# The end of an attention and quantised linear layer kernel: linear layer of batch 6 one group earlier, last rounding on VectorE alone, ten extra matmuls in front of the last transposes

## The chip, the cores and the metric

One core of a Trainium2 chip. The metric is the device time of one execution in microseconds (us), lower is better; several executions are timed and the median is given. One more execution was recorded by the hardware profiler, and all rows below come from it. Engines are named as the profile names them: PE is TensorE's matrix unit (PEld its weight loads), DVE is VectorE, ACT is ScalarE, POOL is GpSimd, SP is SyncE, which here only issues transfers.

## The reference

Eight batches of 512 rows and 128 columns go through an attention with 16 heads of 8 columns, a layer norm, a linear layer whose input is rounded to a 6-bit format in blocks of 32, and a second layer norm.

```python
scores = jnp.einsum('bhqd,bhkd->bhqk', q, k) * scale      # causal softmax behind it
y = jnp.einsum('bhqk,bhkd->bhqd', att, v)
x = _layernorm(x + y @ Wc)
scales = max(max(abs(block)) / 7.5, eps)                  # of each block of 32
q = nearest_on_grid(blocks / scales)                      # the grid of a 6-bit float
x = _layernorm(x + (q * scales) @ wd.T + bias)
```

The rounding to the grid is written in the kernel as two roundings by a large constant, one that falls to the even and one to the odd side (c_even, c_odd are these constants times the power of two of the element); the smaller of the two results is the value: r = (t_q + c) - c for both, then their minimum, then times the block's scale, which gives xq.

## The kernel before

The program of each engine is written out by hand, with semaphores between engines and also inside one. The work is a software pipeline over steps b = -1 to 8. A step has four groups g of four heads, a group has 11 slots s, and n = 4b + g counts the groups. In a slot TensorE computes query scores of group n + 2 (for the row maximum), key scores of group n (bank sk_ps), and the weighted values of group n - 1 (into o_ps, in slots 0, 2, 3, 5 and 6). ACT makes probs from each key score by exp, POOL clears the part above the diagonal (the affine_selects on probs), VectorE takes the maxima.

All else goes through one PSUM bank, misc. The table misc_uses says in which group and slot which use has it: projections, the transpose oT of o_sb, yT and the output projection attn of batch b - 1, then the transpose xqT of the rounded input and the linear layer ffn, both of batch b - 2, in slots 1 and 3 of group 0. A use waits until the use before it in the table has been taken from the bank (use_before), so the order of the table is an order of waits. The consumer of each use stands at a slot of its own engine, in that engine's order: xqT is copied by ACT, ffn is added to x1b by VectorE (r2), oT is divided by the softmax sums by VectorE (divide_by_sums, which writes y). A batch's rounding is done in groups 2 and 3 of step b: VectorE makes t_q, the power of two, c_even and c_odd, in group 3 POOL does the two steps of r_odd and VectorE those of r_even, then VectorE takes the minimum (t_q) and POOL the product xq.

Step 8 has only the weighted values of the last group (n - 1 = 31), and besides the oT of the last heads, the linear layer of batch 6 and its layer norm. Behind the steps stands a passage for batch 7 alone, which has no other work beside it: yT, attn, r1, statistics, rstd on POOL, x1, scales, t_q, rounding, xq, xqT, linear layer, r2, statistics, rstd, out_sb and the store. It is cut into two halves h of 256 columns, so that one engine works on half 1 while the next has half 0. In it POOL does r_odd of half 0 and VectorE all else of the rounding, and last_statistics takes bn_stats and bn_aggr of both halves after both sums.

## Time and profile before

| | |
|---|---|
| median of 3 runs | 437.08 us (436.16 to 444.05) |
| profiled execution | 435.49 us, its span 434.0 |
| TensorE busy | 368.8 us (85%) |
| VectorE busy | 332.1 us (77%) |
| ACT busy | 245.9 us (57%) |
| POOL busy | 226.7 us (52%) |
| TensorE's mean granted clock | 0.933 of full speed |

The span is the time between the first and the last instruction that the profiler recorded. Busy times are sums over the whole span, in which stages with different limits follow each other; the last 20 us, behind the last group, are a stage of their own. The granted clock is a share of 2.4 GHz and has two levels here, 1.0 and 0.5.

### The profile page before, as it was taken

Reading aid. Unit: us, or ns where it says so; the run is one execution under the profiler, and the core shown is the slowest. Engines: PE = TensorE matmul, PEld = TensorE weight load, DVE = VectorE, ACT = ScalarE, POOL = GpSimd, SP = SyncE. Lnnn points to the kernel's source line nnn. Section 1 sums busy time; section 2 is a strip of 40 time slices with the busy share of each in tenths; the row PEclk is TensorE's granted clock in tenths of the full one; section 3 lists DMA queues with packets and bytes.
Section 4 is the critical chain, followed back from the end, with each engine's and each line's share of the span. In section 5 each row is a group of like instructions: output and inputs, shape, how many; then the busy total and the mean of one; then the engine's idle time right before and its main releaser. Section 6 shows DMA issues by size and latency. Waiting matters only on the chain.

```text
span 434.0 us, 9079 instructions
## 1 busy us (share of the span) xinstructions
PE 368.8 (85%) x3317; PEld 200.3 (46%) x3371; DVE 332.1 (77%) x559; ACT 245.9 (57%) x469; POOL 226.7 (52%) x397
## 2 busy tenths in 40 slices
PE   7726996999898999899799998998989898998602
PEld 5413453545454555455355544454545454553402
DVE  8925774567798869987597789877997689776484
ACT  1220264776576667667475766666766675678300
POOL 9600133543468637764476455853676427548552
PEclk9865598999999999999899999999999999999965
DMA  8178147413742375326441564137512640001000
GB/s 246 34 174 201 70 103 175 93 52 87 182 99 51 75 167 117 87 59 142 95 103 48 144 154 98 51 83 172 113 54 70 150 102 25 3 3 52 2 24 24
DMA packets 31708, 41.06 MB, mean 95 GB/s; under 512 B 4128, under 2 KB 28064, under 8 KB 29504
## 3 DMA queue, kind: packets, MB, share of 16 engines
q1 hardware_dynamic: 30832, 39.69, 38.0%
q10 hardware_dynamic: 832, 0.79, 0.8%
q8 instruction: 27, 0.44, 0.5%
q14 instruction: 17, 0.14, 0.1%
HBM read 25.40 MB, written 14.68 MB: 92 GB/s over the span
## 4 chain that ended last, share of the span: by engine, by line
PE 58%; DVE 15%; DMA 10%; POOL 8%; issue 5%; ACT 3%; ACTq 0%; SPq 0%; POOLq 0%; DVEq 0%
PE o_ps L609 16%; PE sq_ps L558 14%; PE sk_ps L583 12%; DMA q_stack<-maxT 7%; DVE neg_max L865 5%; PE sq_ps L562 4%; PE misc L500 2%; POOL r_odd L1229 2%; ACT probs L763 2%; PE misc L532 2%; PE misc L523 2%; DMA k_rows<-e_parts 2%; PE misc L512 1%; DVE t_q L968 1%; POOL r_odd L1225 1%
## 5 line engine op out<-in xcount | busy, mean ns | idle before, releaser
L763 ACT ACTIVATE probs<-sk_ps 128x512 f32<-128x512 f32 x320 | 185.6, 596 | 102.6 <-PE sk_ps L583 87.2
L865 DVE TENSOR_REDUCE neg_max<-sq_ps 128x2 f32<-128x1024 f32 (+2 forms) x192 | 195.8, 1039 | 59.4 <-PE sq_ps L562 59.2
L558 PE MATMUL sq_ps<-k_stack,q_stack 72*128 72x512 bf16 (+3 forms) x512 | 120.5, 316 | 18.2 <-DVE neg_max L865 8.6
L583 PE MATMUL sk_ps<-q_stack,k_stack 128*128 128x128 bf16 (+3 forms) x479 | 107.1, 299 | 13.4 <-DMA q_stack<-maxT 10.9
L609 PE MATMUL o_ps<-probs,v_aug 128*32 128x256 f32 (+1 forms) x1536 | 103.0, 356 | 4.2 <-issue 2.3
L1157 POOL TENSOR_SCALAR_AFFINE_SELECT probs<-probs 128x512 f32<-128x512 f32 x64 | 41.2, 644 | 84.1 <-ACT probs L763 84.1
L558 PEld LDWEIGHTS sq_ps<-k_stack,q_stack 72*128 72x128 bf16 x512 | 47.7, 101 | 80.1 <-issue 35.4
L562 PE MATMUL sq_ps<-neg_mask,ident_bf 128*128 128x128 bf16 (+2 forms) x331 | 81.2, 245 | 0.0
L583 PEld LDWEIGHTS sk_ps<-q_stack,k_stack 128*128 128x128 bf16 x512 | 43.8, 98 | 51.6 <-issue 17.8
L609 PEld LDWEIGHTS o_ps<-probs,v_aug 128*32 128x32 f32 x1536 | 32.5, 109 | 40.1 <-issue 32.1
L1117 POOL TENSOR_SCALAR max_parts<-neg_max 128x16 bf16<-128x16 f32 x32 | 6.5, 204 | 70.2 <-DVE neg_max L865 69.9
L562 PEld LDWEIGHTS sq_ps<-neg_mask,ident_bf 128*128 128x128 bf16 x352 | 35.8, 102 | 4.2 <-issue 2.3
L1166 POOL TENSOR_SCALAR_AFFINE_SELECT probs<-probs 128x512 f32<-128x512 f32 x32 | 23.5, 734 | 0.2 <-issue 0.2
L719 ACT ACTIVATE maxT<-misc 48x128 bf16<-48x128 bf16 x32 | 8.6, 270 | 21.7 <-PE misc L508 17.6
L1170 POOL TENSOR_SCALAR_AFFINE_SELECT probs<-probs 128x512 f32<-128x512 f32 x32 | 20.7, 647 | 0.0
L500 PE MATMUL misc<-xT,w_cer 128*128 128x512 f32 x36 | 19.7, 628 | 0.0
L727 ACT ACTIVATE out_sb<-r,shift,rstd 128x128 f32<-128x128 f32 x28 | 13.4, 489 | 9.2 <-POOL shift L1193 9.2
L1124 POOL TENSOR_TENSOR rstd<-var_eps,neg_half 128x4 f32<-128x4 f32 x14 | 14.2, 1017 | 1.2
L928 DVE TENSOR_SCALAR x<-r,mean_var,rstd 128x128 f32<-128x128 f32 x28 | 12.9, 521 | 0.0
L895 DVE TENSOR_TENSOR r<-misc,x1b 128x512 f32<-128x512 f32 x7 | 4.8, 691 | 10.4 <-PE misc L532 10.4
L1121 POOL TENSOR_SCALAR var_eps<-mean_var 128x4 f32<-128x4 f32 x14 | 2.8, 198 | 18.5 <-DVE mean_var L793 18.0
L788 DVE BATCH_NORM_STATS2 stats<-r 128x6 f32<-128x128 f32 x56 | 12.1, 279 | 0.3
(153 smaller groups left out, 426.5 us busy)
## 6 DMA issues: line engine op xcount, KB each, us to landing
k_stack<-k_rows SPq DMA_DIRECT2D x15, 576.0 KB
q_stack<-q_rows SPq DMA_DIRECT2D x45, 192.0 KB
k_rows<-c_parts SPq DMA_DIRECT2D x24, 192.0 KB, 3.3
k_rows<-e_parts SPq DMA_DIRECT2D x21, 192.0 KB, 3.1
xT<-in_xT_dram SPq DMA_DIRECT2D x8, 256.0 KB, 3.3
x_res<-in_x_dram SPq DMA_DIRECT2D x8, 256.0 KB, 3.0
out_dram<-out_sb SPq DMA_DIRECT2D x7, 256.0 KB, 3.7
probs<-in_downT_dram SPq DMA_DIRECT2D x3, 512.0 KB, 5.1
```

Source lines behind the costliest of these rows:

```text
L500: mm = pe.matmul(misc[:], w_cer[:, kind, :], xT[par][:], start=True, stop=True)
L558: pe.matmul(bank[:, i * width:(i + 1) * width], q[0:STACK, h, qb * P:(qb + 1) * P], k[0:STACK, h, 0:width], start=(i == 0), stop=False, sk ...
L562: mm = pe.matmul(diag, ident_bf[:], neg_mask[:, 0:nh, :], start=False, stop=True, skip_group_check=True)
L583: mm = pe.matmul(ps_t[:, col:col + T - kb * P], k[:, h, kb * P:(kb + 1) * P], q[:, h, kb * P:T], start=True, stop=True, skip_group_check=True)
L609: mm = pe.matmul(o_ps[VW * j:VW * (j + 1), q0:q1], v_aug[par][:, kb, HG * g + j, :], p_t, start=(s == 0 and g % 2 == 0), stop=(s == 6 and ...
L727: ins = nc.scalar.activation(out_sb[:, t, :], r2[:, t, :], ACT.Identity, bias=shift[:, t:t + 1], scale=rstd[1][:, t:t + 1])
L763: nc.scalar.activation(probs[g % 2][:, s // 2, half:half + T], sk_ps[s % 2][:], ACT.Exp, scale=SCALE).then_inc(exp_ready, 1)
L865: nc.vector.tensor_reduce(dst, src, AX.X, ALU.max, negate=True).then_inc(sq_taken, 1)
L1124: nc.gpsimd.tensor_tensor(rstd[i][:], var_eps[i][:], neg_half[:], ALU.pow) \
L1157: nc.gpsimd.affine_select(out=d, in_=d, compare_op=ALU.is_ge, fill=0.0, base=0, pattern=[[0, 2], [0, 2], [1, P]], channel_multiplier=-1) \
L1166: nc.gpsimd.affine_select(out=d, in_=d, compare_op=ALU.is_ge, fill=0.0, base=0, pattern=[[0, HG], [1, P]], channel_multiplier=-1) \
L1170: nc.gpsimd.affine_select(out=d, in_=d, compare_op=ALU.is_ge, fill=0.0, base=0, pattern=[[0, HG], [1, P]], channel_multiplier=-1) \
```

## The change

- In step 7 misc_uses has two more entries, xqT in slot 6 and ffn in slot 9 of group 3, and in step 8 they are gone. So batch 6's linear layer runs in the last group of step 7. Its consumers move with it (ffn_batch): the copy of xqT on ACT to slot 7, r2 and its statistics on VectorE to slot 10, x1b on POOL to slot 3, its rstd and shift on POOL to slot 2 of step 8's group 0.
- For that, batch 6's rounding is taken whole to VectorE, in slot 10 of group 2: six instructions of 512 columns, xq among them. POOL's three for it are gone in step 7.
- In the last passage VectorE does the whole rounding of both halves, half by half. POOL's x1b now waits for xq.
- TensorE runs ten matmuls of 512 columns on the identity, whose results nobody reads, when both halves of t_q are there, ahead of the last transposes.
- last_statistics is called for half 0 before the sum r1 or r2 of half 1.

```diff
@@ misc_uses(b), ffn_batch
+    if b == NB - 1:
+        uses += [(3, 6, "xqT"), (3, 9, "ffn")]
+    if b == NB:
+        uses = [use for use in uses if use[2] not in ("xqT", "ffn")]
+    return uses
+def ffn_batch(b, g, s, usual, last):
+    if (g, s) == usual and 0 <= b - 2 < NB - 2:
+        return b - 2
+    if (b, g, s) == last:
+        return NB - 2
+    return None
...
@@ TensorE, last passage
+            pe.wait_ge(last["t_q_ready"], 2)
+            for _ in range(WARM):
+                pe.matmul(sq_ps[1][:, 1, :], ident_bf[:], ident_bf[:].unsqueeze(1).to_broadcast([P, T // P, P]),
+                          start=True, stop=True)
...
@@ ACT, copy of xqT
-                        if (g, s) == (0, 2) and is_batch(b - 2):
-                            act.wait_ge(bank_ready["xqT"], b - 1)
+                        f = ffn_batch(b, g, s, (0, 2), (NB - 1, 3, 7))
+                        if f is not None:
+                            act.wait_ge(bank_ready["xqT"], f + 1)
...
@@ VectorE, step (r2 and its statistics move likewise, to (NB - 1, 3, 10))
+                            if b == NB - 1 and (g, s) == (2, 10):
+                                dve.wait_ge(magic_ready, 2 * b)
+                                nc.vector.tensor_tensor(r_odd[:], t_q[:], c_odd[:], ALU.add) \
+                                  .then_inc(odd_sum_ready, 1)
+                                nc.vector.tensor_tensor(r_even[:], t_q[:], c_even[:], ALU.add) \
+                                  .then_inc(even_sum_ready, 1)
...
-                            if (g, s) == (3, 2):
+                            if (g, s) == (3, 2) and b < NB - 1:
...
@@ VectorE, last passage
+                dve.wait_ge(last["r1_ready"], h + 1)
+                last_statistics(0, h, r1)
-            last_statistics(0, r1, "r1_ready")
...
             for h in range(2):
+                dve.wait_ge(last["odd_ready"], h + 1)
+                nc.vector.tensor_tensor(flat(r_odd, h), flat(t_q, h), flat(c_odd, h), ALU.add) \
+                  .then_inc(last["odd_sum"], 1)
                 dve.wait_ge(last["even_ready"], h + 1)
                 nc.vector.tensor_tensor(flat(r_even, h), flat(t_q, h), flat(c_even, h), ALU.add) \
                   .then_inc(last["even_sum"], 1)
...
@@ POOL, last passage
-            pool.wait_ge(last["odd_ready"], 1)
-            nc.gpsimd.tensor_tensor(r_odd[:, half], t_q[:, half], c_odd[:, half], ALU.add) \
-              .then_inc(last["odd_sum"], 1)
...
+                pool.wait_ge(last["xq_ready"], h + 1)
```

TensorE at the end of step 7 and in step 8, first as it was. The rows from sk_ps 128x384 on belong to slots 7 to 9, the next ones to step 8; xq and xqT belong to batch 6.

```order
L609 MATMUL o_ps<-probs,v_aug 32x256 x4
L583 MATMUL sk_ps<-q_stack,k_stack 128x384
L583 MATMUL sk_ps<-q_stack,k_stack 128x128
L583 MATMUL sk_ps<-q_stack,k_stack 128x256 x4
L609 MATMUL o_ps<-probs,v_aug 32x256 x4
L528 MATMUL misc<-ident,xq 128x128 x4
L609 MATMUL o_ps<-probs,v_aug 32x256 x8
L532 MATMUL misc<-ffn_wT,xqT 128x128 x4
L609 MATMUL o_ps<-probs,v_aug 32x128 x8
```

The same place in the changed kernel.

```order
L626 MATMUL o_ps<-probs,v_aug 32x256 x4
L545 MATMUL misc<-ident,xq 128x128 x4
L600 MATMUL sk_ps<-q_stack,k_stack 128x384
L600 MATMUL sk_ps<-q_stack,k_stack 128x128
L600 MATMUL sk_ps<-q_stack,k_stack 128x256 x4
L549 MATMUL misc<-ffn_wT,xqT 128x128 x4
L626 MATMUL o_ps<-probs,v_aug 32x256 x12
L626 MATMUL o_ps<-probs,v_aug 32x128 x8
```

The transposes of xq moved in front of the last key scores, and the linear layer in front of all weighted values of step 8.

VectorE from c_odd of batch 6's rounding on (step 7, slot 9 of group 2), as it was; inv_sum and y are the division.

```order
L954 TENSOR_SCALAR c_odd<-pow 128x512
L873 RECIPROCAL inv_sum<-misc 128x32
L879 TENSOR_TENSOR y<-misc,inv_sum 128x4x32 x2
L959 TENSOR_TENSOR r_even<-t_q,c_even 128x512
L963 TENSOR_TENSOR r_even<-r_even,c_even 128x512
L968 TENSOR_TENSOR t_q<-r_even,r_odd 128x512
L895 TENSOR_TENSOR r<-misc,x1b 128x512
```

And in the changed kernel.

```order
L978 TENSOR_SCALAR c_odd<-pow 128x512
L982 TENSOR_TENSOR r_odd<-t_q,c_odd 128x512
L984 TENSOR_TENSOR r_even<-t_q,c_even 128x512
L987 TENSOR_TENSOR r_odd<-r_odd,c_odd 128x512
L990 TENSOR_TENSOR r_even<-r_even,c_even 128x512
L994 TENSOR_TENSOR t_q<-r_even,r_odd 128x512
L997 TENSOR_TENSOR xq<-t_q,mx_scale 128x512
L895 RECIPROCAL inv_sum<-misc 128x32
L901 TENSOR_TENSOR y<-misc,inv_sum 128x4x32 x2
L918 TENSOR_TENSOR r<-misc,x1b 128x512
```

The division moved behind six instructions of the rounding, of which three were POOL's.

## Rows read from the trace of the kernel before

**Rows 1.** Chain of waits, 402.78 on: start us, us on the chain, engine, work

```profile
402.78 1.02 POOL xq L1234
403.94 0.63 PE misc L528 x4
404.57 1.00 PE o_ps L609 x16
405.57 1.09 PE misc L532 x8
406.66 1.05 PE o_ps L609 x24
```

**Rows 2.** Timeline, last group: start us, us, engine, line, operation, out<-in, [idle before <-releaser]

```profile
394.44 0.42 DVE L954 TENSOR_SCALAR c_odd<-pow 128x512 f32<-128x512 f32 x1
396.27 0.36 DVE L873 RECIPROCAL inv_sum<-misc 128x32 f32<-128x32 f32 x1 [1.41 <-PE misc L512]
396.66 0.49 DVE L879 TENSOR_TENSOR y<-misc,inv_sum 128x128 f32<-128x128 f32 x2
...
397.34 1.08 POOL L1166 TENSOR_SCALAR_AFFINE_SELECT probs<-probs 128x512 f32<-128x512 f32 x1
400.95 0.61 PE L583 MATMUL sk_ps<-q_stack,k_stack 128*128 128x384 bf16 x4
403.75 0.64 POOL L1166 TENSOR_SCALAR_AFFINE_SELECT probs<-probs 128x512 f32<-128x512 f32 x1
404.61 0.60 ACT L753 ACTIVATE xqT<-misc 128x512 f32<-128x512 f32 x1 [1.54 <-PE misc L528]
```

**Rows 3.** Two lines of VectorE: duration ns min/median/max, first and last start

```profile
L944 DVE TENSOR_TENSOR t_q<-x,mx_inv x7: 675/676/1743, 124.4 to 392.5; 128x512 f32<-128x512 f32 x7
L959 DVE TENSOR_TENSOR r_even<-t_q,c_even x7: 866/1369/1404, 130.6 to 397.1; 128x512 f32<-128x512 f32 x7
```

**Rows 4.** Timeline of the last batch's rounding, VectorE and POOL

```profile
418.52 2.78 POOL L1256 TENSOR_TENSOR r_odd<-t_q,c_odd 128x256 f32<-128x256 f32 x1 [3.09 <-DVE c_odd L1044]
418.97 0.75 DVE L1050 TENSOR_TENSOR r_even<-t_q,c_even 128x256 f32<-128x256 f32 x2
422.27 1.72 DVE L1067 TENSOR_TENSOR t_q<-r_even,r_odd 128x256 f32<-128x256 f32 x2 [0.69 <-POOL r_odd L1259]
423.92 0.74 DVE L1071 TENSOR_TENSOR xq<-t_q,mx_scale 128x256 f32<-128x256 f32 x2
```

**Rows 5.** Timeline of the last batch's two layer norms: sums, statistics, second var_eps

```profile
411.84 0.80 DVE L1017 TENSOR_TENSOR r<-sq_ps,x_res 128x256 f32<-128x256 f32 x2 [0.55 <-PE sq_ps L648]
414.47 0.19 POOL L1246 TENSOR_SCALAR var_eps<-mean_var 128x2 f32<-128x2 f32 x1
426.81 0.42 DVE L1076 TENSOR_TENSOR r<-o_ps,x1b 128x256 f32<-128x256 f32 x1 [2.14 <-PE o_ps L660]
...
428.00 0.47 DVE L996 BATCH_NORM_STATS2 stats<-r 128x6 f32<-128x128 f32 x2
428.51 0.25 DVE L1000 BATCH_NORM_AGGREGATE mean_var<-stats 128x2 f32<-128x6 f32 x2
429.91 0.19 POOL L1246 TENSOR_SCALAR var_eps<-mean_var 128x2 f32<-128x2 f32 x1
```

**Rows 6.** Timeline of TensorE in the last batch's linear layer

```profile
424.39 1.12 PE L654 MATMUL sk_ps<-ident,xq 128*128 128x128 f32 x4 [12.21 <-DVE xq L1071]
425.55 1.22 PE L660 MATMUL o_ps<-ffn_wT,xqT 128*128 128x128 f32 x4
```

**Rows 7.** Stretches: from:to us, length, busy of PE, PEld, DVE, ACT, POOL, PEclk, DMA share, GB/s

```profile
10.40:13.70 3.30, 2.92 (x4) 1.37 (x5) 3.09 (x6) 0.33 (x1) 3.30 (x4) 0.50 0.32 100
13.75:17.00 3.25, 3.25 (x20) 2.42 (x20) 3.01 (x8) 0.60 (x1) 3.19 (x3) 1.00 0.00 0
37.63:51.28 13.65, 12.30 (x52) 5.93 (x53) 10.79 (x11) 0.87 (x2) 1.15 (x6) 0.50 0.49 136
424.39:434.00 9.61, 3.19 (x12) 2.45 (x12) 3.58 (x15) 0.77 (x2) 1.79 (x4) 0.50 0.09 27
```

More of the change, by code:

```diff
@@ L96, in use_count @@
     return {"projC": b + 3, "projE": b + 3, "projR": b + 3, "v": b + 2,
-            "yT": b, "attn": b, "xqT": b - 1, "ffn": b - 1, "mT": n + 2, "oT": 2 * b + g // 2}[what]
+            "yT": b, "attn": b, "xqT": b - 1 + (g == 3), "ffn": b - 1 + (g == 3), "mT": n + 2, "oT": 2 * b + g // 2}[what]
 def use_happens(what, b, g):
@@ L109, in use_happens @@
         return is_next(b + 1)
-    return is_inner(b - (2 if what in ("xqT", "ffn") else 1))
+    return is_inner(b - (2 if what in ("xqT", "ffn") and g < 3 else 1))
 def use_before(b, i):
-    uses = misc_uses()
+    uses = misc_uses(b)
     while True:
@@ L118, in use_before @@
         if i < 0:
-            i, b = len(uses) - 1, b - 1
-            if isinstance(b, int) and b < -1:
-                return None
+            b -= 1
+            if b < -1:
+                return None
+            uses = misc_uses(b)
+            i = len(uses) - 1
         g, _, what = uses[i]
@@ L491, in use_misc @@
             def use_misc(i, b, par):
-                g, _, what = misc_uses()[i]
+                g, _, what = misc_uses(b)[i]
                 n = GROUPS * b + g
@@ L629, in step @@
                             weigh_values(n - 1, (g - 1) % GROUPS, s, b if g else b - 1, par if g else 1 - par)
-                        for i, (ug, us, what) in enumerate(misc_uses()):
+                        for i, (ug, us, what) in enumerate(misc_uses(b)):
                             if (ug, us) == (g, s) and use_happens(what, b, g):
@@ L955, in step @@
                                   .then_inc(magic_ready, 1)
-                            if (g, s) == (3, 2):
+                            if b == NB - 1 and (g, s) == (2, 10):
[4 more added lines that the diff above has]
+                                  .then_inc(even_sum_ready, 1)
+                                dve.wait_ge(odd_sum_ready, b)
+                                nc.vector.tensor_tensor(r_odd[:], r_odd[:], c_odd[:], ALU.subtract) \
+                                  .then_inc(odd_rounded, 1)
+                                dve.wait_ge(even_sum_ready, b)
+                                nc.vector.tensor_tensor(r_even[:], r_even[:], c_even[:], ALU.subtract) \
+                                  .then_inc(even_rounded, 1)
+                                dve.wait_ge(odd_rounded, b)
+                                dve.wait_ge(even_rounded, b)
+                                nc.vector.tensor_tensor(t_q[:], r_even[:], r_odd[:], ALU.min).then_inc(q_ready, 1)
+                                dve.wait_ge(q_ready, b)
+                                dve.wait_ge(bank_ready["xqT"], b - 1)
+                                nc.vector.tensor_tensor(blocks4(xq), blocks4(t_q), per_block4(mx_scale),
+                                                        ALU.mult).then_inc(xq_ready, 1)
+                            if (g, s) == (3, 2) and b < NB - 1:
                                 dve.wait_ge(magic_ready, 2 * b)
@@ L1051, in _ @@
                   .then_inc(last["even_sum"], 1)
-            for h in range(2):
+                dve.wait_ge(last["odd_sum"], h + 1)
+                nc.vector.tensor_tensor(flat(r_odd, h), flat(r_odd, h), flat(c_odd, h), ALU.subtract) \
+                  .then_inc(last["odd_rounded"], 1)
                 dve.wait_ge(last["even_sum"], h + 1)
@@ L1055, in _ @@
                   .then_inc(last["even_rounded"], 1)
-            half1 = slice(T // 2, T)
-            dve.wait_ge(last["odd_ready"], 2)
-            nc.vector.tensor_tensor(r_odd[:, half1], t_q[:, half1], c_odd[:, half1], ALU.add) \
-              .then_inc(last["odd_sum1"], 1)
-            dve.wait_ge(last["odd_sum1"], 1)
-            nc.vector.tensor_tensor(r_odd[:, half1], r_odd[:, half1], c_odd[:, half1], ALU.subtract) \
-              .then_inc(last["odd_rounded1"], 1)
-            for h in range(2):
+                dve.wait_ge(last["odd_rounded"], h + 1)
                 dve.wait_ge(last["even_rounded"], h + 1)
-                dve.wait_ge(last["odd_rounded" if h == 0 else "odd_rounded1"], 1)
                 nc.vector.tensor_tensor(flat(t_q, h), flat(r_even, h), flat(r_odd, h), ALU.min) \
@@ L1184, in step @@
                                                     ALU.subtract).then_inc(e_parts_ready, 1)
-                        if (g, s) == (0, 8) and is_batch(b - 2):
-                            pool.wait_ge(ln_mean_var[1], b - 1)
+                        f = ffn_batch(b, g, s, (0, 8), (NB, 0, 2))
+                        if f is not None:
+                            pool.wait_ge(ln_mean_var[1], f + 1)
                             settle(pool, settled)
@@ L1253, in _ @@
                 last_rstd(0, h)
-            half = slice(0, T // 2)
-            pool.wait_ge(last["odd_ready"], 1)
-            nc.gpsimd.tensor_tensor(r_odd[:, half], t_q[:, half], c_odd[:, half], ALU.add) \
-              .then_inc(last["odd_sum"], 1)
-            pool.wait_ge(last["odd_sum"], 1)
-            nc.gpsimd.tensor_tensor(r_odd[:, half], r_odd[:, half], c_odd[:, half], ALU.subtract) \
-              .then_inc(last["odd_rounded"], 1)
             for h in range(2):
                 blocks = slice(2 * h, 2 * h + 2)
+                pool.wait_ge(last["xq_ready"], h + 1)
                 nc.gpsimd.tensor_tensor(x1b[:, blocks, :], x1[:, blocks, :],
```

69 lines of the change are left out of this document (36 added, 33 removed).

## The prediction

> **What bounds the kernel now.** I read the chain of waits first, because the edits touch only the end of the program: up to the last group of batch 7 nothing moves on any engine. On the chain between 402.78 and 407.71 the reader is to see the detour that batch 6's linear layer makes through the last softmax group: POOL's xq, TensorE's four transposes, two turns of weighted values, the eight passes of the linear layer, and only then the 24 passes that finish o_ps [rows 1]. The timeline of that stretch shows what these steps waited for [rows 2]. Then I read the timeline of the last batch's end, where each engine works for one other at a time: VectorE is held up at 422.27 by POOL's r_odd: its addition for half 0 took 2.78 us, while VectorE's own of that size run at 0.75 for two [rows 4]. TensorE's transposes there follow 12.21 us of idle time [rows 6] and the clock stands at 0.50, the lower level of 1.2 GHz, to the end [rows 7]. TensorE's 85% over the whole span says nothing here: in the last 20 us hardly anything overlaps, and an instruction on that chain is paid in full.
>
> **Part 1: batch 6's linear layer one group ahead.** Removed from the chain are xq on POOL (1.02 and its hand-over) in front of the transposes; the transposes (0.63) and the linear layer (1.09) are not removed but move in front of the last key scores and exps [rows 1]. So the gain is not their sum, and it has to be built up anew from the point where TensorE comes to slot 6.
>
> First, when is xq there? VectorE ends c_odd at 394.86 [rows 2], and now runs six full-width instructions in a row before it takes the division. With POOL idle one costs 0.68, beside a POOL tensor_tensor 1.37 [rows 3]. POOL now has two affine_selects and x1b in that time, and one of these selects shows what meeting VectorE does to POOL: 1.08 against 0.64 [rows 2]. I take 0.68 for the first and 1.0, half-way, for the other five: 5.7, so xq at 400.6. The division follows (396.27 to 397.15, 0.88 [rows 2]): 401.4. Before, it stood in front of the rounding and was done at 397.15; now TensorE's transposes wait for it too, since they write the bank that it reads. They can start at 401.5; TensorE would have been free for them at 400.95 [rows 2]. So this edit adds a wait of about 0.5 on TensorE. Behind it stand the key scores of slots 7 to 9 and the linear layer; ACT waits with its copy of xqT, which stands in front of the last three exps, and POOL's last selects wait for those exps.
>
> The trace says that VectorE and POOL slow each other here. The Trainium skill, "GPSIMD Engine Reference", section Specifications, gives a reason, that POOL's access to SBUF is shared with VectorE and contended when VectorE reads two SBUF inputs, which all six of these do; the select at 1.08 agrees. Without that contention the six would take 4.1, there would be no wait, and this part would be worth 1.0; with it, 0.5.
>
> Second, from the start of the transposes to the end of o_ps: transposes 0.63 [rows 1], hand-over and copy of xqT 0.64 [rows 2], exp 7 behind it 0.5 (an activation of the copy's shape, overlapping it by 0.1), then the last key score 0.4 with its wait (four take 0.61 [rows 2]), linear layer 1.09, three turns of weighted values 1.4 (two take 1.00), and the last 24 passes 1.05 [rows 1]: 5.7. From 401.5 that is 407.2 where it was 407.71: **0.5 gained**. With no wait it is 1.0 (406.7). With all six at 1.37 (8.2) xq comes at 403.1, the transposes at 404.0, o_ps at 409.7: 2.0 lost. Batch 6's residual sum, statistics and rstd leave the chain, but they were beside it: VectorE has ended them before the last division both times. The store of its out_sb on SP goes out a little earlier, with nothing queued behind that is urgent.
>
> **Part 2: statistics half by half.** In the last layer norm VectorE now takes r2, statistics and mean of half 0 before r2 of half 1. From r2's start t0 = 426.81 the second half's mean is then done at t0 + 2.4 (0.42, 0.47 and 0.25 for each half [rows 5], with hand-overs of 0.03 as between the division's two steps [rows 2]), so POOL's second var_eps starts at t0 + 2.45; before it started at 429.91, t0 + 3.10 [rows 5]. The end follows it directly: **0.65**. In the first layer norm the same count from 411.84 gives 414.3 where var_eps stood at 414.47 [rows 5]: **0.17**. The second half's sum needs its matmuls by t0 + 1.1; four passes at the lower clock take 1.22 [rows 6] and begin well before t0, behind the first half's.
>
> **Part 3: rounding on VectorE alone.** Before, 4.95 us passed from the first r_even (418.97) to xq (423.92) [rows 4]. Now ten half-width instructions stand between. Two of them in a row take 0.75 [rows 4], so one alone is 0.41 and one more behind it 0.34; the two minimums wait for the instruction before, 0.45 each: 3.6 in all. **1.35 gained.** POOL has nothing to do in that time, so nothing slows them. Its x1b, two halves that stood beside the minimums (0.86 each then, against 0.41), now starts when xq is done. Its cover is the 2.9 from xq (423.92) to r2 (426.81); without it the 0.8 of a half would be paid. It can slow the second half of xq to 0.86, 0.45 later; about 0.2 of that could show. Four more instructions on VectorE are the price, already in the sum.
>
> **Part 4: ten matmuls in front of the transposes.** They cost nothing if they end before xq. They wait for both halves of t_q, which lie ahead of POOL's r_odd (418.52 [rows 4]) by the power of two and c_odd, and are 512 columns each, 0.43 at 1.2 GHz, so on before's clock they end by 422.8 at the latest. xq's first half would end at 418.97 + 3.6 + 0.4 = 423.0, so they are through. What they give depends on the clock. At the higher level four transposes take 0.63 and eight passes 1.09 [rows 1], at the lower 1.12 and 1.22 for four [rows 6]; for the first half, on which the end hangs, that is 0.25 and at most 0.67. I take **0.8, or nothing**. The rows point both ways: near the start the clock stood at 0.50 while four long matmuls ran, and at 1.00 right after; but between 37.63 and 51.28 TensorE was busy for 12.30 of 13.65 us and the clock stayed at 0.50 [rows 7]. Here a burst of about the first kind is followed by a pause. I take it as slightly less likely than not, and count 0. The Trainium skill, "TensorE: Matmul & The Clock Gate", Part 1, says that the monitor runs freely and doesn't start over with a kernel, so that the point of the rise moves from run to run; that fits the two rows, and makes this a matter of chance in each execution. By the same page, which advises to warm TensorE up ahead of what counts, the rise would come and the sum would be 0.8 lower.
>
> **The sum.** 0.5 + 0.65 + 0.17 + 1.35 = 2.7. The profiled execution took 435.49 (span 434.0 and 1.5 around it): 432.8. The median shown, 437.08, lies 1.6 above it and the lowest run, 436.16, 0.7. Taken off the median the forecast is 434.4; I put it between the two, at **433.6**.
>
> **The rivals.**
> - *The clock does rise.* 0.8 more: 3.5 in all, 432.8. For it speaks that ten matmuls in a row keep TensorE busy without a gap; against it, the long stretch at 0.50.
> - *The rounding comes too late in the last group.* Transposes after 402.0 and part 1 turns into a loss, up to 2.0; the tail's 2.2 stays: 434.2 to 436.1. For it: 1.37 beside a POOL tensor_tensor, and x1b is one. Against it: the selects and x1b alone fill only half of the time.
> - *Slower.* The same place, further: the division behind the six roundings holds TensorE's bank. The tail's 2.2 are gone when the transposes start at 404.2, which is when the six take 8.4, or 1.4 each. One full-width instruction of this kind did take 1.74 [rows 3]; with six of them xq is at 405.3, the transposes at 406.2, o_ps at 411.9, and the kernel 2.0 slower: 438.3. Against it: 1.74 was the slowest of seven, and POOL would have to work beside all six.
> - *The tail doesn't get shorter:* a wait that I don't see takes the place of POOL's r_odd, such as the ten matmuls running into xq (0.2 between them at the least). Then only parts 1 and 2 are left, 1.3: 435.0.
>
> **How the numbers follow.** Forecast 0.48, clock rises 0.33, late rounding 0.12, slower 0.03, tail not shorter 0.04. The likeliest one alone spans 432.3 to 434.9 (body 0 to 1.0, and the 1.6 between the profiled execution and the median). The range for 8 in 10 takes in the clock (down to 435.49 - 4.0 with the whole body gain, 431.5) and the late rounding (up to 436.1): 431.2 to 436.4. Two per cent is 8.7 us, about what a measurement of this kernel can tell from no change; no case comes near it, since all of the edits' work lies in the last 40 us: faster 0.02, within 0.96, slower 0.02.
>
> **What would show it.** Part 1: xq's end on VectorE near 400.6, TensorE's four transposes at 401.5, and o_ps finished near 407.2; if the transposes wait for xq or the division beyond 402, the late rounding holds. Part 2: VectorE's bn_stats directly behind the first r2, and 0.65 less from the first r2 to the last instruction. Part 3: no POOL row between rstd and x1b, and 3.6 from c_even's end to xq. Part 4: the granted clock behind the ten matmuls. I am wrong if something before 394 moves, or if the tail between xq and r2 takes more than 2.9.

## The result, and the profile after

| | before | after |
|---|---|---|
| median | 435.7 us (22 runs, 432.65 to 444.05) | 430.8 us (22 runs, 428.55 to 437.79) |
| ratio after/before, 95% interval | | 0.990, 0.988 to 0.992 |
| profiled execution, its span | 435.49, 434.0 | 430.64, 429.1 |

The ratios and their intervals, here and below, leave out executions that lasted over 1.5% longer than the fastest of the same kernel; the medians take in all.

The profiled execution became 4.85 us shorter where 2.7 had been forecast. The change begins behind c_odd of batch 6's rounding on VectorE (line 978 in the changed kernel, 954 before), so I read both traces from that instruction's start to the end of the span. It starts at 392.72 now and at 394.44 before [rows 2]: 1.7 us of the 4.85 lie ahead of everything that was edited. Behind it the span lasts 36.38 us now and 39.54 before: **3.16 us shorter**, in these five places.

First, the last group, answering to [rows 2, 3]. VectorE, POOL and TensorE in the timeline of the changed kernel (start us, us, engine, line, operation, out<-in, in brackets the idle time before and its releaser):

```profile
392.72 0.42 DVE L978 TENSOR_SCALAR c_odd<-pow 128x512 f32<-128x512 f32 x1
393.17 0.69 DVE L982 TENSOR_TENSOR r_odd<-t_q,c_odd 128x512 f32<-128x512 f32 x1
393.78 1.18 POOL L1197 TENSOR_SCALAR_AFFINE_SELECT probs<-probs 128x512 f32<-128x512 f32 x1 [1.72 <-ACT probs L785]
393.78 0.68 DVE L984 TENSOR_TENSOR r_even<-t_q,c_even 128x512 f32<-128x512 f32 x1
394.38 1.12 DVE L987 TENSOR_TENSOR r_odd<-r_odd,c_odd 128x512 f32<-128x512 f32 x1
394.92 1.08 POOL L1206 TENSOR_SCALAR_AFFINE_SELECT probs<-probs 128x512 f32<-128x512 f32 x1
395.11 0.64 PE L626 MATMUL o_ps<-probs,v_aug 128*32 128x256 f32 x8 [0.39 <-POOL probs L1197]
395.43 1.12 DVE L990 TENSOR_TENSOR r_even<-r_even,c_even 128x512 f32<-128x512 f32 x1
396.65 0.93 DVE L994 TENSOR_TENSOR t_q<-r_even,r_odd 128x512 f32<-128x512 f32 x1
397.01 1.70 POOL L1219 TENSOR_TENSOR x1b<-x,bias_sb 128x512 f32<-128x512 f32 x1
397.62 1.65 DVE L997 TENSOR_TENSOR xq<-t_q,mx_scale 128x512 f32<-128x512 f32 x1
399.18 0.34 DVE L895 RECIPROCAL inv_sum<-misc 128x32 f32<-128x32 f32 x1
399.56 0.49 DVE L901 TENSOR_TENSOR y<-misc,inv_sum 128x128 f32<-128x128 f32 x2
400.11 0.65 PE L545 MATMUL misc<-ident,xq 128*128 128x128 f32 x4 [0.35 <-DVE y L901]
```

The first of the six runs alone and takes 0.69. The second begins together with a select of POOL (the affine_select on probs) and still takes 0.68, while the select takes 1.18. The next two begin while a select runs and take 1.12 each, the minimum takes 0.93, and xq takes 1.65 beside x1b. TensorE's transposes start 7.39 behind c_odd (before 9.50: 403.94 [rows 1] less 394.44).

The slow select holds up TensorE as well. Its weighted values wait 0.39 for it and begin 2.39 behind c_odd. In the kernel before, the same select took 0.64, and they began at 1.94:

```profile
395.51 0.64 POOL L1157 TENSOR_SCALAR_AFFINE_SELECT probs<-probs 128x512 f32<-128x512 f32 x1 [1.73 <-ACT probs L763]
396.38 0.64 PE L609 MATMUL o_ps<-probs,v_aug 128*32 128x256 f32 x8
```

The chain of waits goes on from there (start us, us on the chain, engine, work), answering to [rows 1]:

```profile
400.11 0.67 PE misc L545 x4
400.80 0.60 ACT xqT L775
402.33 0.89 PE misc L549 x8
403.22 2.35 PE o_ps L626 x48
```

All weighted values of the last group are now one block of 48 passes behind the linear layer, and o_ps is done 12.8 us behind c_odd, 0.4 sooner than before.

Then the last batch alone. These rows of the timeline of the changed kernel answer to [rows 4 to 6]:

```profile
409.71 0.42 DVE L1059 TENSOR_TENSOR r<-sq_ps,x_res 128x256 f32<-128x256 f32 x1 [0.54 <-PE sq_ps L665]
412.13 0.19 POOL L1288 TENSOR_SCALAR var_eps<-mean_var 128x2 f32<-128x2 f32 x1
412.41 0.80 POOL L1291 TENSOR_TENSOR rstd<-var_eps,neg_half 128x2 f32<-128x2 f32 x1
415.67 4.45 PE L670 MATMUL sq_ps<-ident_bf 128*128 128x512 bf16 x10 [5.62 <-DVE t_q L1079]
416.74 0.42 DVE L1093 TENSOR_TENSOR r_odd<-t_q,c_odd 128x256 f32<-128x256 f32 x1
420.48 0.75 DVE L1110 TENSOR_TENSOR xq<-t_q,mx_scale 128x256 f32<-128x256 f32 x2
420.95 0.77 PE L675 MATMUL sk_ps<-ident,xq 128*128 128x128 f32 x4 [0.84 <-DVE xq L1110]
421.87 0.71 PE L681 MATMUL o_ps<-ffn_wT,xqT 128*128 128x128 f32 x4
422.62 0.42 DVE L1115 TENSOR_TENSOR r<-o_ps,x1b 128x256 f32<-128x256 f32 x1 [1.38 <-PE o_ps L681]
425.04 0.19 POOL L1288 TENSOR_SCALAR var_eps<-mean_var 128x2 f32<-128x2 f32 x1
```

From the first r_odd to xq 3.74 pass, and VectorE waits for no other engine in between. The ten matmuls end at 420.12, before xq. The transposes and the first four passes of the linear layer take 0.77 and 0.71 where they took 1.12 and 1.22 [rows 6], so from xq to r2 2.14 pass. The stretches of the changed kernel (from:to us, length, busy of PE, PEld, DVE, ACT, POOL with instructions, granted clock, DMA share, GB/s) say why, answering to [rows 7]:

```profile
409.71:413.20 3.49, 0.34 (x4) 0.14 (x2) 2.81 (x12) 0.00 (x0) 1.88 (x4) 1.00 0.27 75
413.25:420.10 6.85, 4.43 (x10) 1.34 (x10) 6.68 (x25) 0.00 (x0) 0.00 (x0) 0.50 0.00 0
420.10:426.90 6.80, 1.94 (x13) 1.37 (x12) 4.50 (x17) 0.72 (x2) 3.31 (x6) 1.00 0.05 14
```

The clock fell to the lower level at 413.2, TensorE then ran the ten matmuls, and at 420.1, just ahead of the transposes, the clock was at the upper level and stayed there to the last matmul.

### The profile page after: what moved, and what is told of

The parts are those of the page before. It is cut to its first block, busy times and chain, and to the rows that moved or that the text cites. A ratio compares the mean times of both kernels' runs of the same rounds, so it can differ in the third digit from the quotient of the medians.

```text
span 429.1 us, 9153 instructions
## 1 busy us (share of the span) xinstructions
PE 379.0 (88%) x3381; PEld 200.8 (47%) x3381; DVE 335.1 (78%) x564; ACT 245.9 (57%) x469; POOL 221.7 (52%) x392
## 4 chain that ended last, share of the span: by engine, by line
PE 56%; DVE 19%; DMA 10%; POOL 6%; issue 4%; ACT 3%; ACTq 0%; SPq 0%; POOLq 0%; DVEq 0%
PE o_ps L626 15%; PE sq_ps L575 13%; PE sk_ps L600 12%; DMA q_stack<-maxT 7%; DVE neg_max L887 6%; PE sq_ps L579 5%; PE misc L517 2%; POOL r_odd L1271 2%; PE misc L540 2%; PE misc L549 2%; DMA k_rows<-e_parts 1%; DVE t_q L1011 1%; DVE x L952 1%; ACT probs L785 1%; PE misc L529 1%
## 5 line engine op out<-in xcount | busy, mean ns | idle before, releaser
L600 PE MATMUL sk_ps<-q_stack,k_stack 128*128 128x512 bf16 (+3 forms) x512 | 118.4, 304 | 10.5 <-DMA q_stack<-maxT 8.0
L579 PE MATMUL sq_ps<-neg_mask,ident_bf 128*128 128x128 bf16 (+2 forms) x352 | 89.3, 254 | 0.0
L1197 POOL TENSOR_SCALAR_AFFINE_SELECT probs<-probs 128x512 f32<-128x512 f32 x64 | 42.4, 662 | 83.5 <-ACT probs L785 83.5
L600 PEld LDWEIGHTS sk_ps<-q_stack,k_stack 128*128 128x128 bf16 x512 | 43.8, 98 | 49.8 <-issue 16.3
L1206 POOL TENSOR_SCALAR_AFFINE_SELECT probs<-probs 128x512 f32<-128x512 f32 x32 | 23.6, 737 | 0.6 <-ACT probs L785 0.4
L1210 POOL TENSOR_SCALAR_AFFINE_SELECT probs<-probs 128x512 f32<-128x512 f32 x32 | 20.8, 650 | 0.0
L517 PE MATMUL misc<-xT,w_cer 128*128 128x512 f32 x36 | 20.6, 654 | 0.0
L952 DVE TENSOR_SCALAR x<-r,mean_var,rstd 128x128 f32<-128x128 f32 x28 | 14.1, 563 | 0.0
```

The source lines that it names most:

```text
L517: mm = pe.matmul(misc[:], w_cer[:, kind, :], xT[par][:], start=True, stop=True)
L579: mm = pe.matmul(diag, ident_bf[:], neg_mask[:, 0:nh, :], start=False, stop=True, skip_group_check=True)
L600: mm = pe.matmul(ps_t[:, col:col + T - kb * P], k[:, h, kb * P:(kb + 1) * P], q[:, h, kb * P:T], start=True, stop=True, skip_group_check=True)
L952: ins = nc.vector.tensor_scalar(x1[:, t, :], r1[:, t, :], mean_var[0][:, t, 0:1], rstd[0][:, t:t + 1], ALU.subtract, ALU.mult)
L1197: nc.gpsimd.affine_select(out=d, in_=d, compare_op=ALU.is_ge, fill=0.0, base=0, pattern=[[0, 2], [0, 2], [1, P]], channel_multiplier=-1) \
L1206: nc.gpsimd.affine_select(out=d, in_=d, compare_op=ALU.is_ge, fill=0.0, base=0, pattern=[[0, HG], [1, P]], channel_multiplier=-1) \
```

## The experiments

The first question was whether the 4.85 are one gain or two things: 3.16 from the edits and 1.7 from a stretch that the edits don't touch but that changes from run to run. Theory A says the latter. Rival B says that the changed code also makes the part ahead of c_odd shorter. The second was which edit gives what.

I show what each trace says by the same marks: c_odd's start in the span; from there to TensorE's transposes of xq and to o_ps's end; then from o_ps to r1, from r1 to the second half of x, from c_even to xq, from xq to r2, and from r2 to the second var_eps. Two legs are left out since they are the same in every trace: from x to c_even 3.3, from var_eps to the end 4.05 to 4.08. "Whole" is from c_odd to the end.

| kernel | c_odd at | transposes | o_ps | to r1 | to x | to xq | to r2 | to var_eps | whole |
|---|---|---|---|---|---|---|---|---|---|
| before | 394.44 | 9.50 | 13.23 | 4.18 | 3.63 | 5.15 | 2.89 | 3.11 | 39.54 |
| before again | 391.34 | 9.50 | 13.22 | 4.69 | 4.04 | 5.15 | 2.89 | 3.11 | 40.48 |
| part 1 alone | 398.52 | 7.39 | 12.81 | 4.18 | 3.63 | 5.15 | 2.88 | 3.11 | 39.15 |
| parts 2 to 4 alone | 393.38 | 9.58 | 13.30 | 4.69 | 3.54 | 3.94 | 2.64 | 2.43 | 37.88 |
| after, less the ten matmuls | 390.90 | 7.39 | 12.81 | 4.70 | 3.54 | 3.95 | 2.89 | 2.43 | 37.66 |
| after | 392.72 | 7.39 | 12.81 | 4.18 | 3.54 | 3.95 | 2.13 | 2.43 | 36.38 |
| after again | 391.62 | 7.40 | 12.81 | 4.18 | 3.54 | 3.94 | 2.13 | 2.43 | 36.39 |
| after, third time | 396.96 | 7.40 | 12.81 | 4.70 | 3.54 | 3.95 | 2.89 | 2.43 | 37.67 |

### Both kernels unchanged, again

The same code as before, and the same code as after, profiled once more.

> The kernel before once more, unchanged. Theory A (the change gains only behind c_odd of batch 6's rounding, 3.1 us by the two traces, and the rest of the measured 4.9 is how long the stretch ahead of c_odd happened to take): the time from c_odd's start to the end of the span is 39.6 again, while c_odd's start lies anywhere within some 2 us of 394.4; ratio to the kernel before 1.00. Rival B (the change also shortens the stretch ahead, 1.7 us in the two traces): c_odd starts at 394.4 within 0.5, as it did.

> The changed kernel once more, unchanged. Theory A: from c_odd's start to the end 36.4 again, or 37.1 if the clock does not rise behind the ten matmuls; c_odd's start anywhere within some 2 us of 393.5; ratio about 0.992 to 0.993. Rival B: c_odd starts near 392.7 again and the ratio is 0.989.

The kernel before has c_odd at 391.34 this time, ahead of the 392.72 of the changed one, though nothing was changed in it; this is further off than the some 2 us that theory A allowed. By time, twelve executions of the kernel before gave 435.84 us (ratio 0.997, 0.992 to 1.002) and twelve of the changed kernel 432.82 (0.997, 0.993 to 1.001), both beside 35 more of the kernel before with a median of 434.31: here the changed kernel can't be told from the one before, where the first comparison gave 0.990. So times alone don't settle it, and the 1.7 us that B rests on fall by the traces: the stretch ahead of c_odd moves by 3.1 us between two executions of one kernel. And behind c_odd the changed kernel gives 36.39, within 0.01 of its first trace.

The kernel before does not repeat so well behind c_odd: 40.48 against 39.54. The stretches of its second trace show where the 0.94 come from:

```profile
404.20:407.60 3.40, 1.62 (x16) 0.84 (x8) 2.34 (x13) 0.60 (x1) 1.52 (x4) 1.00 0.02 5
407.65:431.80 24.15, 5.26 (x20) 4.22 (x20) 15.05 (x54) 2.42 (x6) 8.73 (x13) 0.50 0.08 22
```

The clock falls at 407.6, ahead of attn, while in the first trace it fell after it. The timeline of TensorE at attn:

```profile
407.93 2.07 PE L648 MATMUL sq_ps<-wc_sb,yT 128*128 128x128 f32 x8 [0.30 <-DVE yT L1013]
```

In the first trace the same eight passes took 1.16. That costs 0.51 up to r1, and 0.41 more up to x, because both halves' sums then stand in front of the statistics and the second one waits for its matmuls.

### Part 1 alone

The changed kernel with the last passage of before: batch 6's linear layer one group ahead, and nothing else.

```diff
@@ VectorE, last passage (POOL, TensorE and the statistics likewise)
-                nc.vector.tensor_tensor(flat(r_odd, h), flat(t_q, h), flat(c_odd, h), ALU.add) \
-                  .then_inc(last["odd_sum"], 1)
...
@@ POOL, last passage
+            nc.gpsimd.tensor_tensor(r_odd[:, half], t_q[:, half], c_odd[:, half], ALU.add) \
+              .then_inc(last["odd_sum"], 1)
```

> Only part 1 (batch 6's linear layer one group earlier and its rounding on VectorE in the step); the last batch's passage as before. Theory A: from c_odd's start to the end of o_ps 12.8 where it was 13.2, and everything behind as before, so 39.1 from c_odd to the end; ratio 0.999. Rival B, if part 1 is what shortens the stretch ahead: c_odd near 392.7 and ratio 0.995.

It gave 435.02 us (1.002, 0.999 to 1.006), no difference that the times can show. The trace: transposes 7.39 and o_ps 12.81 behind c_odd, as in the whole change; 0.42 less than before; all legs behind as before. c_odd itself stood at 398.52, later than in either trace of before, which is the second time that the stretch ahead goes its own way.

### Parts 2 to 4 alone

The kernel before, with the changed last passage. The lines are against the changed kernel.

```diff
@@ misc_uses, ffn_batch: as before the change; VectorE, step
-                            if b == NB - 1 and (g, s) == (2, 10):
...
-                        f = ffn_batch(b, g, s, (0, 4), (NB - 1, 3, 10))
+                        if (g, s) == (0, 4) and is_batch(b - 2):
```

> Only the last batch's passage is changed (statistics by halves, rounding on VectorE, ten matmuls); the steps are as before. Theory A: from c_odd's start to the end of o_ps 13.2 as before, from o_ps to the end 23.6 where it was 26.3 (24.3 if the clock stays low); ratio 0.994. Rival B: the stretch ahead of c_odd is not touched by these edits, so c_odd stays near 394.4 and the ratio is 0.994 too; e2 is then the one that shows B.

432.37 us, ratio 0.996 (0.993 to 1.000). The legs behind x are those of the changed kernel, but for xq to r2, where 2.64 stands between 2.13 and 2.89. The stretches show the clock rise and fall again in the middle of it:

```profile
409.90:420.00 10.10, 4.74 (x15) 2.79 (x16) 8.21 (x35) 1.58 (x4) 1.89 (x4) 0.50 0.09 26
420.10:423.40 3.30, 1.65 (x8) 0.59 (x6) 2.69 (x8) 0.31 (x1) 0.76 (x1) 1.00 0.00 0
```

Its clock fell ahead of attn, as in the second trace of before; against that one it is 2.60 shorter (40.48 less 37.88): 0.50 at the first norm, 1.21 at the rounding, 0.25 between xq and r2, 0.68 at the last norm, less 0.08 ahead of o_ps; these make 2.56, the rest is rounding. From o_ps to the end it takes 24.6, more than the 24.3 that were expected for a low clock, since the clock fell ahead of attn already.

### Without the ten matmuls, and the changed kernel a third time

```diff
-            pe.wait_ge(last["t_q_ready"], 2)
-            for _ in range(WARM):
-                pe.matmul(sq_ps[1][:, 1, :], ident_bf[:], ident_bf[:].unsqueeze(1).to_broadcast([P, T // P, P]),
-                          start=True, stop=True)
```

> The changed kernel without the ten matmuls. Theory (the clock that they raise is worth 0.75, in the stretch from xq to r2 alone): xq to r2 2.9 where the two traces of the changed kernel have 2.13, all other stretches as there, 37.1 from c_odd to the end. Rival (the clock would have risen without them, or the gain there comes from xq's earlier second half): 2.1 to 2.3 again.

One execution: 430.08 us, beside 436.3 for before (median of 7). That is no worse than the changed kernel, but c_odd stood at 390.90; by its stretch behind c_odd, 37.66, it is 1.28 longer than the changed kernel's first trace. The timeline of TensorE at the last linear layer:

```profile
419.65 1.11 PE L671 MATMUL sk_ps<-ident,xq 128*128 128x128 f32 x4 [10.51 <-DVE xq L1106]
420.81 1.22 PE L677 MATMUL o_ps<-ffn_wT,xqT 128*128 128x128 f32 x4
```

Both at the lower clock, xq to r2 2.89: without the ten matmuls the leg of part 4 is as before. This is one execution, but in the two traces of before and in that of part 1 alone, which have no such matmuls either, the leg is 2.88 to 2.89 too. The other 0.52 is an early fall of the clock at attn, ahead of the place where the ten matmuls stood.

> The changed kernel a third time, beside the two versions above. Theory A: 36.4 from c_odd to the end where the clock rises before the transposes and falls after r1, up to 37.7 where not; c_odd's start anywhere from 388 to 397; ratio about 0.992.

The third trace of the changed kernel has the ten matmuls and still no rise (TensorE's timeline, then two stretches):

```profile
420.43 4.45 PE L670 MATMUL sq_ps<-ident_bf 128*128 128x512 bf16 x10 [5.21 <-DVE t_q L1079]
425.72 1.11 PE L675 MATMUL sk_ps<-ident,xq 128*128 128x128 f32 x4 [0.84 <-DVE xq L1110]
426.88 1.22 PE L681 MATMUL o_ps<-ffn_wT,xqT 128*128 128x128 f32 x4
```

```profile
412.60:425.00 12.40, 6.92 (x21) 3.13 (x18) 10.39 (x40) 0.68 (x2) 1.89 (x4) 0.50 0.08 21
425.00:434.60 9.60, 3.19 (x12) 2.44 (x12) 4.41 (x17) 0.77 (x2) 3.31 (x6) 0.50 0.10 27
```

The same ten matmuls, 4.45 us long, 0.84 ahead of the transposes as in the first trace, and the clock stays at 0.50 to the end. So their gain of 0.76 comes in some executions (two of the three traces of the changed kernel, and part of it in the trace of parts 2 to 4) and in others not at all. Of the next two versions, which keep the ten matmuls, one has the gain and one has not. It measured 432.52 us, ratio 0.992 (0.987 to 0.996).

### Where the division stands

The prediction made the place of the division behind six roundings the danger of part 1. Here it stands between the two additions and the two subtractions.

```diff
-                        if (g, s) == (3, 0) and is_batch(b):
+                        if (g, s) == (3, 0) and is_batch(b) and b != NB - 1:
...
                                   .then_inc(even_sum_ready, 1)
+                                divide_by_sums(0, b)
                                 dve.wait_ge(odd_sum_ready, b)
```

> The changed kernel with the division of batch 7's first heads put between the two additions and the two subtractions of batch 6's rounding. Theory of the prediction's part 1 (TensorE waits for VectorE's work as a whole; where the division stands in it doesn't matter): the transposes start 7.4 to 7.6 after c_odd's start, as now (7.4). Rival (the division behind the rounding is what makes TensorE late): they start 0.5 earlier, at 6.9, and o_ps ends 0.5 earlier.

One execution, 427.14 us with c_odd at 388.60. The transposes come 7.27 behind c_odd, 0.12 sooner, now waiting for xq; o_ps 12.66. Both lie between the two expectations, nearer to the theory. VectorE's and POOL's timeline:

```profile
392.45 1.69 POOL L1220 TENSOR_TENSOR x1b<-x,bias_sb 128x512 f32<-128x512 f32 x1
393.12 1.57 DVE L995 TENSOR_TENSOR t_q<-r_even,r_odd 128x512 f32<-128x512 f32 x1
394.73 1.00 DVE L998 TENSOR_TENSOR xq<-t_q,mx_scale 128x512 f32<-128x512 f32 x1
395.88 0.63 PE L545 MATMUL misc<-ident,xq 128*128 128x128 f32 x4 [0.23 <-DVE xq L998]
```

Whatever VectorE instruction meets x1b is the slow one: now it is the minimum, 1.57 where it took 0.93. The order of the division is worth 0.12, not what the wait of the transposes suggests. In this trace, too, the clock stays at 0.50 behind the ten matmuls: xq to r2 takes 2.90.

### x1b two slots later

```diff
-                        f = ffn_batch(b, g, s, (0, 1), (NB - 1, 3, 3))
+                        f = ffn_batch(b, g, s, (0, 1), (NB - 1, 3, 5))
```

> The changed kernel with POOL's x1b of batch 6 moved from slot 3 to slot 5 of the last group, behind VectorE's rounding. Theory (contention with POOL made the last two of the six instructions 0.93 and 1.65 long where 0.68 is the price alone): they take about 0.7 each, xq ends 1.2 earlier, the transposes start when TensorE is free, 0.5 to 0.8 earlier, and o_ps ends 0.4 to 0.8 earlier. Rival (TensorE's own work bounds the group anyhow): o_ps ends within 0.1 of 12.8 behind c_odd.

One execution, 428.26 us with c_odd at 390.57. VectorE, POOL and TensorE in the timeline:

```profile
394.50 0.93 DVE L994 TENSOR_TENSOR t_q<-r_even,r_odd 128x512 f32<-128x512 f32 x1
395.46 0.69 DVE L997 TENSOR_TENSOR xq<-t_q,mx_scale 128x512 f32<-128x512 f32 x1
396.62 1.27 POOL L1219 TENSOR_TENSOR x1b<-x,bias_sb 128x512 f32<-128x512 f32 x1
397.54 0.66 PE L545 MATMUL misc<-ident,xq 128*128 128x128 f32 x4
```

Only POOL's instruction was moved, and VectorE's xq falls from 1.65 to 0.69; the transposes come 6.97 behind c_odd and o_ps 12.39, both 0.42 sooner; for the transposes 0.5 to 0.8 was expected. They now wait for no other engine: their row shows no idle time, so TensorE's own work bounds them. x1b itself is shorter too, 1.27 for 1.70. This shows that the 1.65 was the meeting with x1b and not xq's own. The clock fell during attn here (o_ps to r1 4.38) and rose behind the ten matmuls (xq to r2 2.13).

### Keeping the clock up

If the ten matmuls help only sometimes, more of them, spread over the last passage, should help more often. First eight behind attn, and further ones when x1, t_q and r_odd of half 0 are there, in place of the ten; nobody reads their results either:

```diff
-            pe.wait_ge(last["t_q_ready"], 2)
-            for _ in range(WARM):
...
+            extra(8)
+            for gate, count in (("x1_ready", 8), ("t_q_ready", 10), ("odd_rounded", 8)):
+                pe.wait_ge(last[gate], 1)
+                extra(count)
```

> The changed kernel with 34 matmuls in four groups instead of ten in one (8 right behind the output projection, 8 at x1, 10 at t_q, 8 at the first r_odd), so that TensorE is never idle for more than some 1.5 us before the last transposes. Theory (the ten matmuls gain only where the clock happens to rise before the transposes; here it doesn't fall): granted clock 1.0 from the output projection to r2, xq to r2 2.13, 36.4 from c_odd to the end in every trace. Rival (short groups don't hold the clock): it falls all the same and xq to r2 is 2.6 to 2.9, or the matmuls run into xq and it is longer.

430.31 us (median of 5), ratio 0.989 (0.980 to 0.998). Its two stretches:

```profile
413.30:416.50 3.20, 3.20 (x12) 1.85 (x12) 2.44 (x11) 0.00 (x0) 1.04 (x3) 0.50 0.29 82
416.70:430.20 13.50, 8.62 (x42) 3.86 (x40) 10.74 (x41) 0.72 (x2) 3.97 (x7) 1.00 0.00 0
```

From 416.7 on the clock holds, and xq to r2 takes 2.14. But it had fallen at 413.3, during attn and ahead of the extra matmuls, and o_ps to r1 takes 4.41 where 4.18 is the best seen: whole 36.61. With x1b two slots later besides:

> As e10_clock_throughout without the six matmuls in step 8. Theory: o_ps 12.4, xq to r2 2.13, but o_ps to r1 between 4.2 and 4.7 as the clock happens to fall, 36.0 to 36.5 from c_odd to the end; ratio about 0.991.

431.53 us, 0.992 (0.988 to 0.996). Transposes 6.97 and o_ps 12.39 as with x1b alone; the clock again down from 417.1 to 420.4 (its stretches read as the two above), o_ps to r1 4.67, whole 36.47. So I put three more in front of the last oT and three in front of yT, where TensorE waits for ACT and VectorE:

```diff
                 elif what == "oT":
+                    if b == NB:
+                        extra(3)
                     pe.wait_ge(o_taken, 2 * b + g // 2)
...
+            extra(3)
             pe.wait_ge(bank_taken["oT"], 2 * NB)
```

> The changed kernel with x1b in slot 5, the 34 matmuls in four groups, and three more matmuls each in front of the transposes oT and yT of step 8, in the time in which TensorE waits for ACT's o_sb and VectorE's division. Theory (the clock falls during the sparse work right behind o_ps, at about 16 us behind c_odd in the traces where o_ps to r1 took 4.4 to 4.7, and these matmuls hold it): granted clock 1.0 from o_ps to r2, o_ps 12.4, o_ps to r1 4.2, xq to r2 2.13, and 36.0 from c_odd to the end; ratio to the kernel before about 0.990. Rival (the extra matmuls stand in the way): o_ps to r1 longer than 4.2 at clock 1.0.

Its stretches:

```profile
408.90:424.28 15.38, 11.71 (x59) 5.22 (x56) 11.91 (x45) 2.25 (x5) 3.49 (x8) 1.00 0.06 17
424.28:429.90 5.62, 1.94 (x12) 1.37 (x12) 3.61 (x15) 0.72 (x2) 3.32 (x6) 1.00 0.00 0
```

The clock stands at 1.00 in both stretches, from o_ps until after r2; o_ps to r1 takes 4.12, xq to r2 2.13, and the whole stretch 35.91, the shortest of all: 0.5 to 1.8 below the changed kernel's three traces, and 3.6 and 4.6 below the two of before. By time it is 431.17, ratio 0.992 (0.987 to 0.996), and the changed kernel beside it 432.52 with the same ratio. The difference of the two is too small for these runs, so that it beats the changed kernel is shown by the trace alone, in one execution. Nor does it show that the six matmuls held the clock up to r1: in five of the twelve traces without them (before, part 1 alone, after, after again, the division earlier) it also stood at 1.00 until then.

## Why the prediction was wrong, and where it was right

**How the time and the trace agree.** All runs of this study together are 46 of the changed kernel, mean 432.3 us, and 105 of the one before, mean 435.6: 3.3 less. The traces give 39.54 and 40.48 behind c_odd before, and 36.38, 36.39 and 37.67 now: means 40.0 and 36.8, 3.2 less. So the 4.9 of the first comparison were about 3.3 from the edits. The rest is in the stretch ahead of c_odd, which lasted between 388.6 and 401.2 in thirteen traces of kernels that are the same up to there. By the scatter of the single runs the 3.3 are known to some 0.9 either way, so a gain of less than that ahead of c_odd is not excluded.

**Part 1: right in size, but two errors cancel in it.** The gain was 0.42 for 0.5. xq was expected 6.16 behind c_odd's start and ended at 6.55; transposes 7.06, they came at 7.39; o_ps 12.76, it came at 12.81, since the way from the transposes to it took 5.42 for 5.7. The prediction had TensorE free for the transposes at 6.51 (400.95) and made it wait 0.55 for VectorE. But with x1b two slots later, where they wait for nothing, they start at 6.97: 0.46 of the delay is TensorE's own, because the first select of the group now meets the rounding (1.18 for 0.64) and the weighted values wait for it. Only the other 0.42 is the wait for VectorE. Without it the part is worth 0.84 (12.39), not the 1.0 of the prediction. The guess of 1.0 for five of the six roundings was near in sum (the six last 6.19 against 5.7), but not in kind: 0.68, 1.12, 1.12, 0.93 and 1.65. The division was expected to be the price of this part; moved ahead it gave 0.12, since x1b then met another instruction.

**Part 2: right in sum, and half wrong in kind.** The last norm gained 0.68 for 0.65. The first gained 0.09 for 0.17, since the second rstd takes 0.80 beside VectorE's x, where the count stopped at var_eps. But that is at the upper clock. Where the clock has fallen before attn, it goes from 4.04 (second trace of before) to 3.54, 0.50: with the statistics half by half the wait for the second half's matmuls is covered. The prediction had only the trace with the higher clock there and did not ask what the lower one would cost in the old order.

**Part 3: right.** 3.74 from the first addition to xq for 3.6; from c_even to xq 1.20 gained for 1.35. VectorE got two more instructions there (ten for eight), not the four that the prediction names; its sum counts the ten.

**Part 4: the term of the sum that failed.** The price was right at both ends: 0.8 or nothing was expected, the first two traces show 0.76 and the third nothing. What failed is the choice between them, "slightly less likely than not", which put nothing into the sum; its rival "the clock does rise" is what the first trace shows. The prediction let the long stretch at 0.50 [rows 7] speak against the burst. In eight traces extra matmuls met the lower level in the last passage. With them the clock rose in six (the changed kernel twice, parts 2 to 4, x1b two slots later, the two with spread groups) and stayed low in two (the changed kernel the third time, the division earlier); in the four traces without any it never rose there. So the rise was the likelier case; how likely it is, so few traces don't fix. By the Trainium skill, "TensorE: Matmul & The Clock Gate", Part 1, the monitor runs freely and the point of the rise differs between runs of one kernel; the three traces of the changed kernel agree (risen at 420.1 in the first, not at all in the third).

**The sum, and the step that cost more.** 2.7 was forecast behind c_odd, 3.16 came in the first pair of traces: 0.42 + 0.09 + 1.20 + 0.76 + 0.68, and 0.01 of rounding. That is 0.5 off: part 4's 0.76, less 0.28 by which the other parts fell short. The forecast of 433.6 was 2.8 above the median of 430.8. Beside this 0.5, the base makes 0.6: 435.49 of one profiled execution and 437.08 of three runs were put together to 436.3, and the median of 22 runs is 435.7. The largest piece, 1.7, is in neither: the medians differ by 4.9, the traces by 3.16 behind c_odd and by 1.7 ahead of it. The prediction held that up to the last group "nothing moves on any engine" and put that stretch at nothing. That no edit touches it was right; that it lasts equally long in every execution was the step that failed. Runs of the kernel before lie between 428.9 and 444.1, and single runs of the same kernel scatter by about 3 us, so three of them don't fix a median to better than some 2 us. The range 431.2 to 436.4 took in the unknown costs of the edits, but the scatter only as the 1.6 between these two numbers. The median of 430.8 lies 0.4 below it; the two later medians of the same kernel, 432.8 and 432.5, lie inside, so that the first fell outside is in part chance.

**The rivals.** The late rounding and the slower kernel fell: transposes came 7.39 behind c_odd, where the late rounding was to begin at 7.56 (402.0) and the slower kernel at 9.8 (404.2). It was near for the first. POOL's x1b slowed one of the six, xq; the shorter selects slowed three others, and less. "The tail not shorter" fell too: the ten matmuls end 0.36 before xq. "Wrong if something before 394 moves" was badly chosen as a sign: c_odd moved by 1.7 and in an unchanged kernel by 3.1.

**What stays open:** what makes the stretch ahead of c_odd last 388.6 to 401.2 us. No run was made for it, but the traces show where the largest piece lies. From one batch's c_odd to the next the last interval is the same in all thirteen, 37.8 to 38.0; the second varies most, 45.0 to 49.8. On the chain of waits the transfer of the row maxima stands in it, here in the two traces of before (start us, us on the chain):

```profile
202.07 5.95 DMA q_stack<-maxT
202.37 4.16 DMA q_stack<-maxT
```

It took 4.1 to 4.6 us in the seven traces whose interval lasts 45.0 to 45.5, and 5.1 to 6.0 in the other six, 46.1 to 49.8. In the first trace of before TensorE was idle for 2.67 us until it landed, the clock then stood at 0.50 for some 3 us, and TensorE's work in the interval took 44.0 us instead of 42.6: with the 1.8 of the transfer that is 3.2, about what c_odd moved by between the two traces. Why the transfer itself lasts longer in some executions stays open.

## What to carry to other kernels

Where an edit touches only the end, compare the traces from the last instruction that both share, not the times: here that gave 36.38, 36.39 and 37.67 for three executions whose starts differ by 5 us. A saving by the clock has two values; price it by rows at either level, say in which executions it comes, and look at each leg once with the lower clock. If an instruction on the path must read SBUF, look at what the neighbour engine runs in the same microsecond: moving one POOL instruction on which no engine was waiting was worth as much as the whole reordering of batch 6's linear layer, 0.42.

## What the hardware showed that I had not expected

The clock fell in a stretch in which TensorE was not idle throughout: in the second trace of before it was busy for 1.62 of 3.40 us at the full clock, and then stood at 0.50. That cost 0.51 at attn, and 0.41 more at the layer norm of before. In the first trace of before the same work left the clock at 1.00 until 416.4, so the same instructions gave both. In the last passage it is therefore not enough to prepare the last linear layer; with three more matmuls in each of two waits, besides the 34, the clock stood up to r2 in the one trace that I have of it. The Trainium skill, "TensorE: Matmul & The Clock Gate", Part 1, gives an idle stretch as what lets the clock fall, and for another kernel frequent short idle times between groups of matmuls; this trace is like the second, with no idle time of TensorE above 0.97 us in the stretch.

VectorE and POOL slow each other, and these rows show by how much. A two-input VectorE instruction of 512 columns takes 0.68 to 0.69 alone, a select 0.64, POOL's x1b 1.27. Where two meet, the one that began first is not longer for it, and the later one is longer by nearly what was left of the first. In the changed kernel's first trace these are the two subtractions, 0.44 longer with 0.58 and 0.57 left of a select; x1b, 0.43 longer with 0.57 left of the minimum; and xq, 0.97 longer with 1.09 left of x1b. So a short POOL instruction costs little and a long one much: 1.12 beside a select, 1.57 to 1.65 beside x1b. The Trainium skill, "GPSIMD Engine Reference", Specifications, names the SBUF access that POOL shares with VectorE, contended when VectorE reads two SBUF inputs; the run with x1b two slots later agrees, xq 0.69 for 1.65 with nothing else moved.
